# Folding rows h and h+128 on VectorE before a Fourier transform on TensorE, with ScalarE taking the square sums

## The chip, the cores and the metric

The kernel runs on the eight cores of one Trainium2 chip. Each core works on one image of the batch and the cores exchange nothing. The metric is the device time of the slowest core, in microseconds, as the median of several runs.

## The reference

The input x is (8, 256, 256, 64). Two layers follow each other, each with a residual:

```python
x = x + silu(spectral(gn(x), fw0, fw1) + gn(x) @ W_res + b_res)   # layer 0, 16 modes each way
x = x + spectral(gn(x), kernel_re, kernel_im)                      # layer 1, 17 columns of modes
```

`gn` normalizes over the image in 32 groups of two channels: it needs the sum and the sum of squares of each group over all pixels. `spectral` is a real two-dimensional Fourier transform of which only the low frequencies are kept (up to 16 up and down in height, 16 or 17 in width), a 64x64 complex matrix per kept frequency, and the inverse transform. A height frequency kx needs the sums over h of x times cos and sin of 2 pi kx h / 256.

## The kernel before

All is float32. Each core holds its image in on-chip memory as `x` (128 partitions, 64 channels, J = 2, 256 columns): partition h and j together give the image row h + 128 j. There are three stages, one after the other on each engine's queue: `forward0` (load x, transform it, statistics), `pixels0` (mix of layer 0, inverse transform, residual product, silu, add, and with it the transform of the result for layer 1), `pixels1` (mix of layer 1, inverse, add, store).

**The transform along height.** `Forward.tensor` (L188) takes a unit of 512 columns in two halves (`a`), each through a stationary matrix `rows_h` of 64 columns (`RP`): 17 cosines and 16 sines, 33 rows (`FR`) and padding. The halves go to partitions 0 to 63 and 64 to 127 of one sum bank. The contraction over 256 rows is two matmuls of 128 rows (`j`), so four matmuls a unit; the profile records two instructions for each. An engine copies the bank to `rows` (L890 in this stage), `Forward.turn` (L197) transposes it in four pieces, and VectorE copies the wanted columns into `u` (`keep`, L930). Two buffers each for the sums, the rows and the transposed rows tie these together. The transform of the width (`column_transform`, L284) starts when all units are kept.

**The tile loop of pixels0.** The image is finished in 32 tiles of 8 columns. For tile n: TensorE forms the residual product (`residual`, L857) and adds the inverse rows (L772), ScalarE applies silu in place (L908), VectorE adds to x (L950). The sums `z` are double buffered: the residual of tile n waits for the add of tile n-2. Tiles 0 to 15 also carry one inverse transform each (L745, L754, L759). When tiles 0 to 15 are added, the left half of the image is whole and its 8 units of 8 channels are transformed during the loop, one behind each odd tile from 17 on (`units_at`); the 8 units of the right half follow the loop (`units_after`). A unit is, on TensorE: its four matmuls, then the transposes of the unit before; on ScalarE: the copy of the rows and the squares of two channel groups of four (L897); on VectorE: the squares of the other two (L939) and the copy-out of the unit before.

**The transfers of pixels0.** SyncE issues them in order: the pixels of tile n (512 KB, three buffers) when tile n-3 is done, then, behind tile 18, a wait for the last inverse transform and the first 1 MB of layer 1's weights, behind tile 20 the table of the width transform, behind tiles 27 and 29 two more weights, and behind the loop four. Seventeen such weights are used by the mix of layer 1 (L569), which has eight buffers; the ninth load waits for the first weight to be used.

**The last stage.** For each of 32 banks of two channels, TensorE forms column sums (L1004), ScalarE rounds them (L1030) and an exact split is completed by one subtraction-like sum: by VectorE from the bank itself (L1057) where `by_dve[m]`, else by GpSimd (L1050) from a copy that ScalarE makes (L1029). GpSimd also repeats the stationary matrices, one operation for two banks (L678). TensorE then forms the rows (L1018), VectorE adds them to x (L1067) and SyncE stores the bank (512 KB, L993).

Of the kernel before, what the change touches and what calls it, by code (L numbers as in the profile page):

```python
# [20 lines left out]
P = 128  # L21
# [9 lines left out]
FR = 2 * KX - 1  # L31
# [15 lines left out]
CC = 4  # L47
# [36 lines left out]

def tables():
# [6 lines left out]
    rows[:, :FR] = np.concatenate([c, s[:, 1:]], 1)  # L92
# [77 lines left out]
class Forward:  # L170
# [20 lines left out]

    def turn(self, pe, n):
# [12 lines left out]
    def by_block(self, n):  # L205

        return self.tr(n).rearrange("p (i a r) -> p i a r", a=2, r=RP)[:, :, :, 0:FR]
# [70 lines left out]
def column_transform(nc, lay, sp, u, tab, kx):  # L278

    cols = slice(kx % PER_BANK * 2 * lay.KYR, (kx % PER_BANK + 1) * 2 * lay.KYR)  # L280
    rows = [(kx, 0)] + ([(KX - 1 + kx, 1)] if kx else [])
# [81 lines left out]
def forward0(nc, d, lay, t, k, x, spec, ss, weights, banks, temp):  # L363

    raw = {"inv_h": k["a_inv_h"], "inv_w": temp.sb("raw_inv_w", [YR, W])}
    hi, masked = temp.sb("hi", [P, 2, H], F32R), temp.sb("masked", [P, 2, H])
# [27 lines left out]
    def gpsimd(pool):  # L394
# [8 lines left out]
        for i, (name, lo) in enumerate(lows):  # L403
            q = raw[name].shape[0]
            pool.wait_ge(high, i + 1)
            nc.gpsimd.tensor_scalar(masked[0:q, i], hi[0:q, i].bitcast(F32), lo, None, ALU.mult).then_inc(split, 1)
        for i, (name, lo) in enumerate(lows):
            q = raw[name].shape[0]
            pool.wait_ge(split, i + 1)
            nc.gpsimd.tensor_tensor(k[name][:], masked[0:q, i], raw[name][:], ALU.add).then_inc(tables_split, 1)  # L410
# [33 lines left out]
    def vector(dve):  # L444
        def keep(n):
            dve.wait_ge(F.turned, n + 1)
            src = F.by_block(n).rearrange("p (c v) a r -> p v c a r", v=V)
            for v in range(V):
                to = u[v][:, :, CC * n:CC * (n + 1)].rearrange("p r (a c) -> p c a r", a=2)
# [331 lines left out]
def pixels0(nc, d, t, k, x, u, rows, squares, wide, cols_w1, spec, ss, G, xt, weights0, weights, spectrum0, banks, mix_args):  # L781
# [18 lines left out]
    W1_AT = {2 * QT + 2: 0, 3 * QT + 3: 1, 3 * QT + 5: 2}  # L800
# [17 lines left out]

    def half_image(eng, n):
        eng.wait_ge(added, HALF * (place(n)[0] + 1))  # L820

    def sync(sync):
        mix.sync(sync)
        for n in range(TILES):
# [5 lines left out]
            if n in W1_AT:  # L830
                if W1_AT[n] == 0:
                    G.all_done(sync)
                weights.load(sync, W1_AT[n])
            if n == 2 * QT + 4:
                sync.dma_start(cols_w1, d["cols_w1"]).then_inc(cols_in, 16)
        sync.wait_ge(pixels, TILES)
        for r in range(len(W1_AT), weights.early):
            weights.load(sync, r)

    def tensor(pe):  # L840
        def unit(n):
            v, c = place(n)
            half_image(pe, n)
            F.tensor(pe, n, lambda a, j: x[:, c + UC // 2 * a:c + UC // 2 * (a + 1), j, v * P:(v + 1) * P])
# [42 lines left out]
    def scalar(act):  # L887
        def unit(n):
            F.ready_to_copy(act, n)
            nc.scalar.activation(rows[:, n % 2], F.pd(n), ACT.Copy).then_inc(F.copied, 1)  # L890
            half_image(act, n)
            for i in range(0, UG, 2):
                count = UG // 2 * n + i // 2
# [316 lines left out]
```

## Time and profile before

| | |
|---|---|
| median of 3 runs | 371.56 us (370.13 to 371.84) |
| profiled execution | 370.36 us, span of its slowest core 368.6 us |
| spans of the eight cores | 362.5 to 368.6 us |
| TensorE busy / weight loads | 296.8 / 217.4 us |
| VectorE, ScalarE, GpSimd busy | 191.0, 177.5, 62.0 us |
| DMA | 86.40 MB, mean 234 GB/s |

All rows are of the slowest core of one profiled execution; L12 is line 12 of the kernel. A busy time is what the instructions took, added without counting an overlap twice. Starts are counted from the first instruction.

### The profile page before, as it was taken

The page shows a single profiled execution, that of the slowest core. Times are in us where ns is not written, and L with a number is a line of the kernel's source. Part 1 is how long each engine was busy: PE and PEld are TensorE (multiplying, and loading weights), DVE is VectorE, ACT ScalarE, POOL GpSimd, SP SyncE. Part 2 cuts the span into 40 slices and gives each one's busy share as a digit, 9 for nine tenths or more (in the row PEclk, how much of TensorE's full clock was granted, in tenths as well). Part 3 has the DMA queues.
Part 4 walks back from the last instruction along what each step waited for, and adds up shares of the span by engine and source line. Part 5 has one row for each costly group of instructions (what it writes and reads, how often), then busy time and mean ns, then how long its engine had stood idle before and what let it go on. Part 6 is the DMA issues. An engine that isn't in the chain of part 4 may idle for free. (4 is left out here: it accounts for less than half of the span.)

```text
span 368.6 us, 7379 instructions; the slowest of 8 cores (362.5 to 368.6 us)
## 1 busy us (share of the span) xinstructions
PE 296.8 (81%) x2984; PEld 217.4 (59%) x2984; DVE 191.0 (52%) x426; ACT 177.5 (48%) x328; POOL 62.0 (17%) x91
## 2 busy tenths in 40 slices
PE   0687787977664899999989999999976656879972
PEld 0122232856663898999866776633856545657750
DVE  0233333353320873767654655677354322699993
ACT  1476677042210864565555655577332212776750
POOL 0000400200000302222000000000200000998860
PEclk9999999978897655999999999999989989585565
DMA  7999999979994003556483467191038991289997
GB/s 156 307 350 333 345 353 341 335 284 302 327 329 160 2 0 119 205 190 218 152 325 122 171 229 285 36 372 52 3 116 285 327 373 51 115 354 360 345 351 300
DMA packets 17774, 86.40 MB, mean 234 GB/s; under 512 B 2432, under 2 KB 3148, under 8 KB 11468
## 3 DMA queue, kind: packets, MB, share of 16 engines
q1 hardware_dynamic: 16704, 85.21, 66.7%
q10 hardware_dynamic: 1036, 0.71, 0.9%
q8 instruction: 24, 0.39, 0.5%
q14 instruction: 10, 0.08, 0.1%
HBM read 69.14 MB, written 16.78 MB: 233 GB/s over the span
## 5 line engine op out<-in xcount | busy, mean ns | idle before, releaser
L188 PE MATMUL k_banks<-k_x,k_rows_h 128*64 128x512 f32 x256 | 63.7, 619 | 22.1 <-DMA k_x<-in_x 22.1
L857 PE MATMUL k_banks<-k_wscaled,p_xt 128*128 128x128 f32 x512 | 70.0, 291 | 1.1 <-DMA p_xt<-in_xt 1.0
L857 PEld LDWEIGHTS k_banks<-k_wscaled,p_xt 128*128 128x128 f32 x512 | 65.6, 204 | 3.2 <-issue 2.2
L950 DVE TENSOR_TENSOR k_x<-k_x,k_banks 128x1024 f32<-128x1024 f32 x32 | 39.1, 1221 | 40.2 <-ACT k_banks L908 40.2
L908 ACT ACTIVATE k_banks<-k_banks 128x1024 f32<-128x1024 f32 x32 | 32.3, 1008 | 39.4 <-PE k_banks L772 39.4
L188 PEld LDWEIGHTS k_banks<-k_x,k_rows_h 128*64 128x64 f32 x256 | 15.9, 138 | 50.2 <-issue 32.6
L440 ACT ACTIVATE first_squares<-k_x 128x1024 bf16<-128x1024 f32 x32 | 33.5, 1048 | 19.7 <-DMA k_x<-in_x 19.7
L1067 DVE TENSOR_TENSOR k_x<-k_x,k_banks 128x1024 f32<-128x1024 f32 x32 | 37.8, 1216 | 4.2 <-PE k_banks L1018 4.1
L1018 PE MATMUL k_banks<-p_g,k_inv_h 102*128 102x512 f32 x64 | 32.4, 602 | 5.2 <-DVE k_x L1067 3.6
L455 DVE COPY w_rows<-k_banks 128x512 f32<-128x512 f32 x16 | 11.1, 692 | 45.6 <-PE k_banks L188 45.6
L569 PE MATMUL k_banks<-w_ring,m_xw_xw 128*32 128x128 f32 (+2 forms) x540 | 20.1, 296 | 12.7 <-issue 10.6
L1050 POOL TENSOR_TENSOR p_g<-p_raw,p_hi 102x512 fp32r<-102x512 f32 x21 | 26.8, 1282 | 5.4 <-ACT p_hi L1030 5.3
L569 PEld LDWEIGHTS k_banks<-w_ring,m_xw_xw 128*32 128x32 f32 (+1 forms) x540 | 18.0, 122 | 14.2 <-issue 11.4
L772 PE MATMUL k_banks<-p_g,k_inv_h 102*128 102x512 f32 x64 | 24.2, 461 | 0.9 <-DVE p_g L759 0.8
L759 DVE TENSOR_TENSOR p_g<-k_banks,p_g 102x512 fp32r<-102x512 f32 x32 | 21.6, 686 | 3.8 <-ACT p_g L754 3.8
L754 ACT ACTIVATE p_g<-k_banks,k_lo 102x512 fp32r<-102x512 f32 x32 | 21.5, 686 | 3.4 <-PE k_banks L745 3.3
L1030 ACT ACTIVATE p_hi<-k_banks,k_lo 102x512 fp32r<-102x512 f32 x32 | 21.7, 686 | 2.4 <-PE k_banks L1004 1.7
L569 PE MATMUL k_banks<-w_ring,m_xw 128*32 128x128 f32 (+2 forms) x432 | 16.3, 297 | 7.8 <-issue 5.4
L678 POOL CAST p_repeats<-p_y 102x408 fp32r<-102x408 f32 x16 | 14.3, 901 | 47.1 <-DVE p_y L602 47.1
L641 DVE TENSOR_SCALAR m_xw_xw<-f_spec,k_st 128x17 f32<-128x17 f32 x68 | 11.1, 235 | 19.0 <-PE k_banks L569 19.0
L1018 PEld LDWEIGHTS k_banks<-p_g,k_inv_h 102*128 102x128 f32 x64 | 14.7, 285 | 10.5 <-issue 8.5
L1004 PEld LDWEIGHTS k_banks<-k_inv_w,p_repeats 102*102 102x102 f32 x64 | 16.0, 257 | 8.2 <-POOL p_repeats L678 2.5
(99 smaller groups left out, 385.8 us busy)
## 6 DMA issues: line engine op xcount, KB each, us to landing
w_ring<-in_w SPq DMA_DIRECT2D x27, 1024.0 KB, 12.8
k_x<-in_x SPq DMA_DIRECT2D x16, 1024.0 KB, 30.3
p_xt<-in_xt SPq DMA_DIRECT2D x32, 512.0 KB, 3.8
out<-k_x SPq DMA_DIRECT2D x32, 512.0 KB, 4.5
late_ring<-in_w SPq DMA_DIRECT2D x4, 1024.0 KB, 12.2
m_w<-in_w SPq DMA_DIRECT2D x2, 1024.0 KB, 12.1
first_raw_sel<-in_sel ACTq DMA_DIRECT2D x1, 310.0 KB
f_cols<-in_cols_w SPq DMA_DIRECT2D x1, 136.0 KB, 6.4
```

The source lines that it names most:

```text
L188: mm = self.nc.tensor.matmul(self.pd(n)[RP * a:RP * (a + 1)], self.k["rows_h"][:, j * RP:(j + 1) * RP], src(a, j), start=(j == 0), stop=(j ...
L440: nc.scalar.activation(squares[:, g % 2], x[:, CG * g:CG * (g + 1)].rearrange("p c j w -> p (c j w)"), ACT.Square, accum_out=ss[:, 0, g:g ...
L569: mm = nc.tensor.matmul(self.sums(n)[QUADRANT * g:QUADRANT * g + rows, first * C:(first + len(modes)) * C], self.xw[at][:, sign, kx * PAIR ...
L759: self.nc.vector.tensor_tensor(self.to(m), self.sums(m), self.to(m).bitcast(F32), ALU.add).then_inc(self.done, 1)
L772: return self.nc.tensor.matmul(z, self.k["inv_h"][:, j * P:(j + 1) * P], self.g[half][:, i], start=False, stop=True, skip_group_check=True)
L857: nc.tensor.matmul(by_column[:, :, 2 * i:2 * i + 2], xt[:, slot(n), (i * J + j) * P:(i * J + j + 1) * P], k["wscaled"][:].rearrange("p (o ...
L908: nc.scalar.activation(here, here, ACT.Silu).then_inc(silu, 1)
L950: nc.vector.tensor_tensor(here, here, z[:, n % 2].rearrange("p j (c w) -> p j c w", w=WB), ALU.add).then_inc(added, 1)
L1018: mm = nc.tensor.matmul(z[:, m % 2, j], k["inv_h"][:, j * P:(j + 1) * P], g[:, m % RING], start=True, stop=True, skip_group_check=True)
L1030: nc.scalar.activation(hi[:, m % RING], sums(m), ACT.Copy, scale=k["lo"][0:SPLITS * IR, 1:2]).then_inc(high, 1)
L1050: nc.gpsimd.tensor_tensor(g[:, m % RING], raw[:, m % RING], hi[:, m % RING].bitcast(F32), ALU.add).then_inc(done_p, 1)
L1067: nc.vector.tensor_tensor(here, here, z[:, n % 2].rearrange("p j (c w) -> p c j w", w=W), ALU.add).then_inc(added, 1)
```

## The change

1. The rows of the transform are ordered by the parity of kx: even kx in columns 0 to 16 of `rows_h`, odd kx in columns 32 to 47 (`row_of`); `FR` becomes 34, one of them empty. For even kx the factors at h and h+128 are equal, for odd kx opposite.
2. In `pixels0`, 12 of 16 units (0 to 7, 9, 11, 13, 15) are folded: VectorE writes x(h) + x(h+128) and x(h) - x(h+128), 1024 elements a partition each, and TensorE transforms each by 32 stationary columns, with a contraction of 128 rows and not 256. Four matmuls of 512 columns remain, on the four 32-column tiles of the array, writing four different quarters of the bank. The fold of unit i's sum stands behind VectorE's add of tile 15+2i, that of its difference behind tile 16+2i; behind the loop both folds stand ahead of the unit before. The even buffer is free when the even matmuls have read it, the odd one when the unit is done.
3. In the folded units ScalarE takes all four square sums (unit 15: two), two behind the unit's tile and two behind the next, and behind the loop after the next unit's copy.
4. The fold buffer lies where a weight buffer was. The weight load behind tile 18 and its wait go; the width table is loaded there; loads stand behind tiles 27 and 29, four behind the loop, and the seventh waits until all units are transformed. The other buffers of the stage move.
5. In the last stage VectorE completes banks 0 to 3 and then each fourth (6, 10, ... 30), 11 in all as before, and not each third.
6. In `forward0` GpSimd's table split uses one buffer and runs the two tables after each other.

```diff
+def row_of(kx, part):
+    return kx // 2 + (part * (KX // 2) if kx % 2 == 0 else KX + part * (KX // 2))
...
+    def tensor_folded(self, pe, n, folded, used):
+        if n >= self.BUFS:
+            pe.wait_ge(self.copied, n - self.BUFS + 1)
+        for parity in range(2):
+            folded.wait(pe, n, parity)
+            for a in range(2):
+                at, col = RP * a + RP // 2 * parity, RP // 2 * parity
+                mm = self.nc.tensor.matmul(self.pd(n)[at:at + RP // 2], self.k["rows_h"][:, col:col + RP // 2], folded.half(parity, a),
+                                           start=True, stop=True, skip_group_check=True)
+            mm.then_inc((used, self.summed)[parity], 1)
...
+    def make(self, dve, n, parity, summed):
+        i = self.units.index(n)
+        x0, x1 = self.source(n)
+        if i and parity:
+            dve.wait_ge(summed, self.units[i - 1] + 1)
+        elif i:
+            dve.wait_ge(self.used, i)
+        self.nc.vector.tensor_tensor(self.buffers[:, parity], x0, x1, (ALU.add, ALU.subtract)[parity]).then_inc(self.made[parity], 1)
...
-    W1_AT = {2 * QT + 2: 0, 3 * QT + 3: 1, 3 * QT + 5: 2}
+    W1_AT = {3 * QT + 3: 0, 3 * QT + 5: 1}
+    folds_at = {2 * QT + 2 * i + parity - 1: (i, parity) for i in range(QT) for parity in range(2)}
...
+    def squares_of(n, scalar):
+        mine = range(UG) if n in folded.units and n < UNITS - 1 else range(0, UG, 2)
+        return [i for i in range(UG) if (i in mine) == scalar]
...
-                if W1_AT[n] == 0:
-                    G.all_done(sync)
                 weights.load(sync, W1_AT[n])
-            if n == 2 * QT + 4:
+            if n == 2 * QT + 2:
                 sync.dma_start(cols_w1, d["cols_w1"]).then_inc(cols_in, 16)
         sync.wait_ge(pixels, TILES)
-        for r in range(len(W1_AT), weights.early):
+        for r in range(len(W1_AT), weights.early - 1):
             weights.load(sync, r)
+        sync.wait_ge(F.summed, UNITS)
+        weights.load(sync, weights.early - 1)
...
             if n in units_at:
-                unit(units_at[n])
+                copy_rows(units_at[n])
+                square(units_at[n], slice(0, 2))
+            elif n - 1 in units_at:
+                square(units_at[n - 1], slice(2, UG))
         for n in units_after:
-            unit(n)
+            copy_rows(n)
+            square(n - 1, slice(2, UG))
+            square(n, slice(0, 2))
...
         for n in units_after:
+            if n + 1 in folded.units:
+                fold(n + 1, 0)
+                fold(n + 1, 1)
             unit(n)
...
-    by_dve = [m % 3 == 0 for m in range(BANKS)]
+    by_dve = [m < PG or m % PG == 2 for m in range(BANKS)]
```

## Rows read from the trace of the kernel before

**Rows 1.** The page, part 1: busy time, share of the span, instructions.

```profile
PE 296.8 (81%) x2984; PEld 217.4 (59%) x2984; DVE 191.0 (52%) x426; ACT 177.5 (48%) x328; POOL 62.0 (17%) x91
```

**Rows 2.** Windows of the slowest core: busy us of each engine, clock, DMA share, GB/s.

```profile
195.00:205.00 10.00, 10.00 (x71) 7.13 (x68) 6.77 (x13) 6.01 (x13) 0.00 (x0) 1.00 0.46 159
250.00:255.00 5.00, 5.00 (x26) 1.81 (x24) 3.62 (x11) 3.63 (x10) 0.00 (x0) 1.00 0.03 13
275.00:280.00 5.00, 5.00 (x164) 4.80 (x160) 2.76 (x15) 1.96 (x5) 0.00 (x0) 0.88 0.53 180
290.00:300.00 10.00, 4.01 (x130) 3.53 (x133) 2.41 (x13) 1.58 (x4) 0.00 (x0) 1.00 1.01 333
```

**Rows 3.** Timeline, two tiles and unit 2: start us, duration us, engine, line, operation.

```profile
200.17 1.22 DVE L950 TENSOR_TENSOR k_x<-k_x,k_banks 128x1024 f32<-128x1024 f32 x1 [1.74 <-ACT k_banks L908]
...
201.28 1.94 PE L188 MATMUL k_banks<-k_x,k_rows_h 128*64 128x512 f32 x8
...
202.19 0.14 PEld L188 LDWEIGHTS k_banks<-k_x,k_rows_h 128*64 128x64 f32 x2 [0.29 <-issue]
202.42 1.22 DVE L950 TENSOR_TENSOR k_x<-k_x,k_banks 128x1024 f32<-128x1024 f32 x1 [1.03 <-ACT k_banks L908]
...
203.14 0.66 PE L197 MATMUL k_banks<-k_ident,f_rows 128*128 128x128 f32 x4
```

**Rows 4.** Groups by form, whole span: busy us, mean ns, idle before.

```profile
L939 DVE SCALAR_TENSOR_TENSOR f_squares<-k_x 128x512 bf16<-128x512 f32 x32 | 20.7, 685 | 0.0
...
L569 PE MATMUL k_banks<-w_ring,m_xw_xw 128*32 128x128 f32 x420 | 18.8, 312 | 9.7 <-issue 7.6 <-DVE m_xw_xw L641 2.1
...
L930 DVE COPY f_u<-k_banks 128x264 f32<-128x264 f32 x16 | 9.9, 619 | 4.8 <-PE k_banks L197 4.6
```

**Rows 5.** Timeline behind the loop, units 8 to 15.

```profile
240.51 0.60 ACT L890 ACTIVATE f_rows<-k_banks 128x512 f32<-128x512 f32 x1 [0.64 <-PE k_banks L188]
...
241.01 0.62 ACT L897 ACTIVATE f_squares<-k_x 128x512 bf16<-128x512 f32 x1
...
257.69 0.60 ACT L890 ACTIVATE f_rows<-k_banks 128x512 f32<-128x512 f32 x1 [0.64 <-PE k_banks L188]
...
259.69 2.52 PE L284 MATMUL k_banks<-f_cols,f_u 128*64 128x68 f32 x39 [0.69 <-DVE f_u L930]
```

**Rows 6.** Timeline around tile 18, SyncE and VectorE; then the waits of the loop.

```profile
183.59 0.33 SPq L475 DMA_DIRECT2D w_ring<-in_w  x1
...
184.37 2.58 SPq L829 DMA_DIRECT2D p_xt<-in_xt  x2
...
192.00 1.22 DVE L950 TENSOR_TENSOR k_x<-k_x,k_banks 128x1024 f32<-128x1024 f32 x1 [1.88 <-ACT k_banks L908]
...
195.46 1.22 DVE L950 TENSOR_TENSOR k_x<-k_x,k_banks 128x1024 f32<-128x1024 f32 x1 [2.25 <-ACT k_banks L908]
...
PE k_banks L857 <- DMA p_xt<-in_xt: 1.0, 1, 1.0
```

**Rows 7.** Timeline, start of the last stage.

```profile
317.63 1.22 PE L1018 MATMUL k_banks<-p_g,k_inv_h 102*128 102x512 f32 x2 [0.48 <-POOL p_g L1050]
...
320.96 2.50 DVE L1067 TENSOR_TENSOR k_x<-k_x,k_banks 128x1024 f32<-128x1024 f32 x2 [0.85 <-PE k_banks L1018]
...
323.98 3.48 DVE L1067 TENSOR_TENSOR k_x<-k_x,k_banks 128x1024 f32<-128x1024 f32 x3
```

**Rows 8.** Last stage: a window of it, and the stores of all of it.

```profile
340.00:345.00 5.00, 4.89 (x16) 3.88 (x15) 4.75 (x7) 3.61 (x7) 4.25 (x5) 0.50 1.02 343
...
L993 SPq DMA_DIRECT2D out<-k_x x32: 332/332/348, 318.0 to 362.6; - x32
...
DMA to landing us min/median/max: 2.7/4.5/5.6
```

**Rows 9.** The chain that ended last: start us, duration us, what.

```profile
341.97 1.19 PE k_banks L1018 x2
...
346.30 1.19 PE k_banks L1018 x2
```

More of the change, by code:

```diff
@@ L30 @@
 KX = 17
-FR = 2 * KX - 1
+FR = 2 * KX
 IR = 2 * KX
@@ L91, in tables @@
     rows = np.zeros((H, RP))
-    rows[:, :FR] = np.concatenate([c, s[:, 1:]], 1)
+    for kx in range(KX):
+        for part, t in enumerate((c, s)[:1 + (kx > 0)]):
+            parity, i = divmod(row_of(kx, part), KX)
+            rows[:, parity * RP // 2 + i] = t[:, kx]
     out["rows_h"] = rows.reshape(J, P, RP).transpose(1, 0, 2).reshape(P, J * RP)
@@ L280, in column_transform @@
     cols = slice(kx % PER_BANK * 2 * lay.KYR, (kx % PER_BANK + 1) * 2 * lay.KYR)
-    rows = [(kx, 0)] + ([(KX - 1 + kx, 1)] if kx else [])
+    rows = [(row_of(kx, part), part) for part in range(1 + (kx > 0))]
     terms = [(row, t, v) for row, t in rows for v in range(V)]
@@ L778, in ahead, with pixels0 @@
     return [Inverse.PASS + n] if n < Inverse.PASS else []
-def pixels0(nc, d, t, k, x, u, rows, squares, wide, cols_w1, spec, ss, G, xt, weights0, weights, spectrum0, banks, mix_args):
+def pixels0(nc, d, t, k, x, u, rows, folds, squares, wide, cols_w1, spec, ss, G, xt, weights0, weights, spectrum0, banks, mix_args):
     XT = xt.shape[1]
@@ L817, in group, with squares_before @@
         return x[:, CG * g:CG * (g + 1), :, v * P:(v + 1) * P].rearrange("p c j w -> p (c j) w"), ss[:, v, g:g + 1]
+    def squares_of(n, scalar):
+        mine = range(UG) if n in folded.units and n < UNITS - 1 else range(0, UG, 2)
+        return [i for i in range(UG) if (i in mine) == scalar]
+    def squares_before(n, scalar):
+        return sum(len(squares_of(m, scalar)) for m in range(n))
     def half_image(eng, n):
         eng.wait_ge(added, HALF * (place(n)[0] + 1))
+    folded = Folded(nc, t, folds, [n for n in range(UNITS) if n < QT or n % 2],
+                    lambda n: [x[:, place(n)[1]:place(n)[1] + UC, j, place(n)[0] * P:(place(n)[0] + 1) * P] for j in range(J)])
     def sync(sync):
@@ L843, in unit @@
             half_image(pe, n)
-            F.tensor(pe, n, lambda a, j: x[:, c + UC // 2 * a:c + UC // 2 * (a + 1), j, v * P:(v + 1) * P])
+            if n in folded.units:
+                F.tensor_folded(pe, n, folded, folded.used)
+            else:
+                F.tensor(pe, n, lambda a, j: x[:, c + UC // 2 * a:c + UC // 2 * (a + 1), j, v * P:(v + 1) * P])
             if n:
@@ L887, in scalar, with copy_rows, square @@
     def scalar(act):
-        def unit(n):
+        def copy_rows(n):
             F.ready_to_copy(act, n)
             nc.scalar.activation(rows[:, n % 2], F.pd(n), ACT.Copy).then_inc(F.copied, 1)
+        def square(n, part):
             half_image(act, n)
-            for i in range(0, UG, 2):
-                count = UG // 2 * n + i // 2
+            for count, i in list(enumerate(squares_of(n, True), squares_before(n, True)))[part]:
                 if count >= 2:
@@ L929, in keep, with fold @@
             dve.wait_ge(F.turned, n + 1)
-            nc.vector.tensor_copy(u[v][:, :, c:c + UC].rearrange("p r (a c) -> p c a r", a=2), F.by_block(n)).then_inc(F.kept, 1)
+            nc.vector.tensor_copy(u[v][:, :, c:c + UC].rearrange("p (q r) (a c) -> p c a q r", q=2, a=2), F.by_block(n)).then_inc(F.kept, 1)
+        def fold(n, parity):
+            half_image(dve, n)
+            folded.make(dve, n, parity, F.summed)
         def unit(n):
             half_image(dve, n)
-            for i in range(1, UG, 2):
-                count = UG // 2 * n + i // 2
+            for count, i in enumerate(squares_of(n, False), squares_before(n, False)):
                 if count >= 2:
@@ L1143, in build @@
             first = forward0(nc, d, L0, a, k, x, spec0[:], ss, weights0, banks, p)
-        second = pixels0(nc, d, c, k, x, (u0, u1), rows1, squares, wide1, cols_w1[:], spec1[:], ss, G0, G0.xt, weights0, weights1,
+        second = pixels0(nc, d, c, k, x, (u0, u1), rows1, folds, squares, wide1, cols_w1[:], spec1[:], ss, G0, G0.xt, weights0, weights1,
                          first.spectrum, banks, (spec0[:], xw0, *sets0))
```

49 lines of the change are left out of this document (33 added, 16 removed).

## The prediction, made before the changed kernel was run

> **What bounds the kernel now.** I read the page's first part for the shares, the windows of the slowest core for the stages, then the timeline inside each stretch that the change touches. TensorE leads with 81% of the span [rows 1], but that average hides four regimes [rows 2]. In the tile loop (shown 195 to 205 us) TensorE is busy all the time at full clock, 2.4 GHz, with VectorE and ScalarE at 6 to 7 tenths: the loop is TensorE's. In the eight units after the loop (250 to 255 us) TensorE is still full, ScalarE and VectorE stand at 7 tenths. In the mix of layer 1 TensorE packs 164 instructions into 5 us at first, then waits for weights with the DMA at 100% (290 to 300 us). Its stream restarts when the first of the 17 rows is mixed, so whatever delays the start of that mix delays its end as much: time won or lost before 270 us is kept whole. In the last stage four resources are near their limit together [rows 8]: TensorE busy at half clock (1.2 GHz), VectorE 95%, DMA 100%, GpSimd 85%.
>
> **The loop's eight units (0 to 7).** The order on each engine decides. On tile n TensorE does residual and rows, ScalarE the silu, VectorE the add, and the change puts the second fold of unit i behind the add of tile 16+2i, while TensorE starts unit i right after the rows of tile 17+2i. In today's trace that is the pair around 200 us [rows 3]: VectorE's add of the even tile starts at 200.17, TensorE's unit at 201.28. The unit has four steps of two 64-column matmuls side by side, a step taking 0.43 us (0.47 the first); weights load one step ahead, for the last one at 202.19, and the transposes begin at 203.14, 1.86 us after the unit's start: three steps, and 0.52 us from the start of the last. The folded unit has half the moving columns: two steps if all four 32-column tiles are fed at once.
>
> Are they? Instructions 128 columns wide, a quarter of 512, take 312 ns each in the mix [rows 4], yet 164 TensorE instructions are through in 5 us, one per 30 ns [rows 2]. A 512-column record's step of 0.43 us is 0.107 us per 128 columns; 107/30 is 3.5 at once, mostly on 32-column tiles. So four together is possible, saving two steps, 0.87 us a unit.
>
> But the fold of the odd rows must be there. Its price: VectorE's two-operand operation on 512 elements from SBUF takes 685 ns [rows 4], 533 at 0.96 GHz plus 152; for 1024 that is 1.22 us, the same as the add that has that size [rows 3]. An instruction follows the one before 1.14 us after its start, so the second fold runs 201.31 to 202.53. With 0.1 us allowed for the semaphore TensorE begins the odd half 1.35 us into the unit. The even half (fold issued a tile earlier, VectorE's idle time before each add, 1.0 to 1.7 us, covers it) has run its two steps by 0.9, so TensorE idles 0.4 us, then needs two more steps, the first again 0.47: the transposes begin at 1.35 + 0.47 + 0.52 = 2.34 us instead of 1.86. The fold does not shorten the unit, it lengthens it by 0.48 us, and everything behind it in TensorE's queue (the transposes of unit i-1, the next residual) moves along. Nothing gives this back, as TensorE was full. 8 x 0.48 = **+3.8 us**. Bounds: a fold without fixed cost, 1.07 us, gives 0.33 a unit, +2.6; one that costs twice the 512-element row, 1.37, gives 0.63, +5.0. In the loop ScalarE's two more squares (2 x 0.61 us) and VectorE's folds in place of squares (2.28 for 1.22) fit in their idle time: ScalarE then works some 5.3 of 7.4 us, VectorE 5.4. A silu can come 0.1 to 0.4 us late, which the double-buffered sums allow.
>
> **The eight units behind the loop (8 to 15).** Here the cover is thin. ScalarE copies a unit in 0.50 us and takes a square sum in 0.61, with 0.1 at the end of a group [rows 5]. Today it does 8 copies and 16 squares in 8 x 2.455 us (TensorE's pace: 240.51 to 257.69 in seven units). After: units 9, 11, 13 give it four squares each, and two of unit 7 hang over: 24 squares. Up to the last copy stand 7 copies, 22 squares and the gaps: 3.5 + 13.4 + 0.7 = 17.6 us, where today 257.69 - 240.51 = 17.2 pass, most of its waits included. So ScalarE becomes the bound just where TensorE gets shorter. VectorE has in two units folds 2.28, squares 1.22, two copies out 1.25 [rows 4] = 4.75 us against 4.91, no gain there either, and its odd fold again comes about 0.2 us behind the second even step. The last rows copy feeds the last transposes and the last copy out, for which the column transform waits (259.69, 0.69 idle). Stepping through the queues, the transform starts 1.1 us later with the 0.48 of unit 7 already counted above: **+0.6 us**. Bounds: -0.8 if ScalarE kept up and TensorE had 0.2 us from each of four folded units; +1.5 if one square pair more fell behind the last copy.
>
> The row order costs nothing: the copies out take 272 instead of 264 elements (+0.02 us, covered by the wait for transposes), and the column transform has as many matmuls.
>
> **Weights and tables.** Today SyncE, behind tile 18's transfer, waits until VectorE has ended the inverse transforms, loads 1 MB at 183.59 and only then issues the next two tiles [rows 6]. Tile 19 arrives late: TensorE waits 1.0 us for it, and from add to add it is 3.46 us (192.00 to 195.46) where two tiles without a unit between them are 2.25 apart [rows 3]. The change drops that load and wait; the 136 KB table that takes their place is an eighth of the bytes. **-1.2 us**; that is all there is on this core, so the bounds are 0 and -1.2. The loads at tiles 27 and 29 stay as they are. Seven weights are still there for the mix: four go out at 236 behind the loop, and the last, issued at about 258 when the last unit is summed, has an idle DMA queue and the whole column transform ahead of the mix. Cost nothing; uncovered it would be a 1 MB load, about 3 us at 333 GB/s [rows 2]. The moved buffers and GpSimd's one buffer for the two table products (its work there lies under the input load, with nothing waiting before the first mix) are free.
>
> **The last stage.** Banks 1 and 2 are summed by GpSimd today, behind its own repeats; TensorE's row matmul at 317.63 waits 0.48 us for one of them, and VectorE's add behind it [rows 7]. By the change VectorE sums banks 0 to 3 (a 512-element operation each, some 0.69 us [rows 4]), so adds 1 to 3 follow VectorE and a half-clock TensorE, one per 1.2 us. The first store goes at 318.0, and adds 2 to 5 end today at 322.2, 323.5, 325.2, 326.3; stepping it through I get 320.9, 322.1, 323.9, 325.1, a lead of 1.2 us. From there the DMA is full at 1.44 us a store (44.6 us for 31) [rows 8] and passes the lead on. **-1.2 us**. Later VectorE has 5.57 us of work in four banks instead of 4.35 in three (1.39 for 1.45 each), hidden by the DMA's 1.44. Bounds: 0, if half-clock TensorE eats the lead, and -2.9: a store lands 2.7 us behind its issue at best and 5.6 at worst, which is all the backlog there is to win.
>
> **Sum.** 3.8 + 0.6 - 1.2 - 1.2 = +2.0 us. The profiled run took 370.36 us, its span 368.6, 1.8 outside; the median is 371.56, and the difference is laid on it: **373.6 us**. What this kernel's measurement can tell from no change is 0.5%, 1.9 us.
>
> **Rivals.**
> *The folds come in time (faster).* If the odd fold were ready when TensorE reaches the unit, two steps go: the loop wins 8 x 0.87 = 7.0. With the tail's +0.6 and the two gains: 0.6 - 7.0 - 1.2 - 1.2 = -8.8, 362.8 us. All of it needs the fold 1.35 us earlier relative to TensorE; from 0.48 us earlier on, the loop starts to win. For it: the four-way rate above. Against it: the order in time of [rows 3]. The Trainium skill ("TensorEngine Tiling (Array Packing)", Theoretical Speedup) gives up to 4x for 32 columns and up to 2x for 64, which speaks for this rival's time; the same page (PSUM Bottleneck) warns that the copies out may then bound, which speaks for the +0.6 of the tail.
> *The gains balance the loss (no change).* The cheap fold (+2.6), the tail's +0.6, the stall -1.2 and the whole backlog -2.9: -0.9, 370.7 us. For it: the DMA has idle time only in the ramp, which is where the change works. Against it: no row shows an operation of VectorE without its fixed cost.
> *The last stage gives nothing (slower yet).* TensorE at half clock needs 4.33 us for three banks, 1.44 each [rows 9], and may hold the pace whatever VectorE does; tail at its worst: 3.8 + 1.5 - 1.2 = +4.1, 375.7 us. Against it: in the ramp GpSimd is late too.
> *The gaps in the loop lower TensorE's clock.* Today a wait of 1.0 us in the loop [rows 6] leaves it at 1.00, so waits of 0.4 should. At half clock the eight units alone would add 8 x 1.8 us. The Trainium skill ("TensorE: Matmul & The Clock Gate", Part 1) has idling lower the clock; by it this would come out above 385, and the trace so far speaks against it.
>
> **Chances and range.** Forecast 0.48 (own range 371.9 to 375.5); folds in time 0.10; balance 0.22; last stage gives nothing 0.17; clock or else 0.03. Slower by over 0.5% (above 373.4): over half of the forecast's chance and all of the third and fourth, 0.47. Faster (below 369.7): the first rival and a third of the balance, with part of the rest, 0.19. Same 0.34. Bounds added up: 2.6 - 0.8 - 1.2 - 2.9 = -2.3 and 5.0 + 1.5 = +6.5; all at once is unlikely above, so 369.0 to 377.0, leaving out the first rival and the last.
>
> **What would show it.** In the profile after: in the loop TensorE idle about 0.4 us before the odd half with VectorE's fold as releaser, and two tiles with a unit taking 7.4 us instead of 2 x 2.25 + 2.46 = 6.96; no wait for the tile's transfer; ScalarE above 95% between units 8 and 15; the fourth store 4.1 us behind the first instead of 5.5. The forecast fails if the odd half starts with the even one, if the tail runs shorter than 8 x 2.455 us, or if the last stage shortens by over 2 us.

## The result and the profile after

The changed kernel takes 372.67 us (median of 21 runs), the kernel before 371.25 us beside it (21 runs); ratio 1.0038, 95% interval 1.0022 to 1.0055: 1.4 us slower, real but under the 0.5% that stood for "the same". Timed again with the last experiments, the ratio was 1.0034 (1.0008 to 1.0060). The forecast was +2.0 us. Executions in which the cores of one die ran longer at a lower granted clock (one of the changed kernel took 391.2 us) are left out of all ratios and, in the experiments, of the times and means too.

The page of the slowest core (371.3 us; the profiled executions differ by a few us in their slowest core, so stages are compared below and not spans), in the lines that answer to [rows 1]:

```profile
span 371.3 us, 7438 instructions; the slowest of 8 cores (359.5 to 371.3 us)
...
PE 295.4 (80%) x2984; PEld 214.0 (58%) x2984; DVE 204.4 (55%) x406; ACT 190.7 (51%) x372; POOL 62.1 (17%) x91
...
ACT  1466577142211865656467676799242210788740
...
PEclk9999999989698657999999999999899988669655
```

TensorE's busy time fell by 1.4 us only, between two different cores, though the folded units stream half the columns. The group of their matmuls shows why:

```profile
L208 PE MATMUL k_banks<-folds_folds,k_rows_h 128*32 128x512 f32 x96 | 23.4, 605 | 2.0 <-DVE folds_folds L245 2.0
```

That is 1.95 us for each of 12 units, and an unfolded unit took 1.94 [rows 3]: the halves overlap too little to save busy time. ScalarE shows 9 in the slices behind the loop.

Stage by stage, means over eight cores and two profiled executions of each kernel, worked out from the first and last starts of the lines that bound a stage (in the loop after, in the tail and, but for one effect below, in the column transform, one core stays within 0.1 us of another). The copy-out itself, 0.7 us, stands in no row:

```
us                                         before   after   difference
start to last inverse transform (L803)     179.1    179.4      +0.3
to last add (tile 31, L1018)                54.2     56.1      +1.9
to last copy-out (L995), the tail           21.8     21.9      +0.1
column transform to first mix matmul        13.3     14.2      +0.8
first to last matmul of the mix             36.3     36.1      -0.2
to the first store                           8.7      8.3      -0.4
first store to end of span                  51.1     50.1      -1.0
```

**The loop.** Its timeline at a unit, core 4, answers to [rows 3]:

```profile
213.57 1.22 DVE L1018 TENSOR_TENSOR k_x<-k_x,k_banks 128x1024 f32<-128x1024 f32 x1 [1.53 <-ACT k_banks L968]
...
214.68 1.05 PE L208 MATMUL k_banks<-folds_folds,k_rows_h 128*32 128x512 f32 x4
214.71 1.22 DVE L245 TENSOR_TENSOR folds_folds<-k_x 128x1024 f32<-128x1024 f32 x1
...
215.97 1.05 PE L208 MATMUL k_banks<-folds_folds,k_rows_h 128*32 128x512 f32 x4 [0.25 <-DVE folds_folds L245]
...
216.96 0.66 PE L217 MATMUL k_banks<-k_ident,f_rows 128*128 128x128 f32 x4
...
222.06 1.05 PE L208 MATMUL k_banks<-folds_folds,k_rows_h 128*32 128x512 f32 x4
```

The even half starts at 214.68 with its first matmuls, VectorE's second fold starts 0.03 us later behind its add and ends at 215.93; the odd half starts at 215.97, 1.29 us into the unit, and the transposes at 216.96, 2.28 us into it (2.34 forecast, 1.86 before). TensorE idles 0.25 us before the odd half, where 0.4 was forecast, as the even half lasts 1.05 us and not 0.9. The next unit comes at 222.06: 7.38 us for two tiles, 7.4 forecast. All 24 folds, and who waited for them (us, times):

```profile
L245 DVE TENSOR_TENSOR folds_folds<-k_x x24: 1202/1214/1218, 182.5 to 255.4; 128x1024 f32<-128x1024 f32 x24
...
  PEld k_banks L208: 11.1, 12
  PE k_banks L208: 2.0, 8
```

The weights of the odd half wait in all twelve folded units (PEld is the weight load), the matmuls themselves in the eight of the loop, 0.25 us each. A fold takes 1.21 us, 1.22 forecast. No core waits for tile 19's pixels any more.

**The tail and the column transform**, answering to [rows 5]:

```profile
242.15 1.65 PE L208 MATMUL k_banks<-folds_folds,k_rows_h 128*32 128x512 f32 x8
...
243.73 0.66 PE L217 MATMUL k_banks<-k_ident,f_rows 128*128 128x128 f32 x4
...
244.63 0.58 ACT L949 ACTIVATE f_rows<-k_banks 128x512 f32<-128x512 f32 x1
...
249.25 0.59 ACT L949 ACTIVATE f_rows<-k_banks 128x512 f32<-128x512 f32 x1
...
258.51 0.60 ACT L949 ACTIVATE f_rows<-k_banks 128x512 f32<-128x512 f32 x1
...
259.17 0.65 PE L217 MATMUL k_banks<-k_ident,f_rows 128*128 128x128 f32 x4 [0.91 <-ACT f_rows L949]
...
260.53 3.68 PE L329 MATMUL k_banks<-f_cols,f_u 128*64 128x68 f32 x31 [0.71 <-DVE f_u L995]
```

A folded unit goes from start to transposes in 1.58 us (242.15 to 243.73), but ScalarE sets the pace: its copies at 244.63 and 249.25 are two units apart by 4.62 us. The last copy, at 258.51, is 16.84 us behind that of unit 8 in the mean of the cores (17.6 forecast, 17.2 before) and keeps the last transposes waiting for 0.91 us. Then comes what was not foreseen. The windows from the tail on (columns as in [rows 2]):

```profile
244.00:248.00 4.00, 4.00 (x24) 1.34 (x22) 3.98 (x7) 4.00 (x14) 0.00 (x0) 1.00 1.01 279
258.00:260.00 2.00, 0.91 (x7) 0.44 (x5) 2.00 (x7) 2.00 (x7) 0.00 (x0) 1.00 0.45 70
260.00:262.00 2.00, 1.47 (x14) 1.47 (x15) 1.17 (x5) 1.62 (x3) 0.00 (x0) 0.66 0.94 385
262.00:264.00 2.00, 2.00 (x20) 2.00 (x19) 0.00 (x0) 0.00 (x0) 0.00 (x0) 0.50 0.21 82
264.00:266.00 2.00, 2.00 (x30) 1.93 (x28) 0.00 (x0) 0.00 (x0) 0.00 (x0) 0.99 0.00 0
```

TensorE, at the 2.4 GHz level through the tail, drops to the 1.2 GHz level at about 261 us, behind the two gaps of 0.91 and 0.71 us, and the column transform takes 15.0 us instead of 13.3 (1.6 more, unrounded). In this execution cores 0, 1 and 4 show it, in a second one cores 0, 1, 5, 6 and 7; in two executions of the kernel before none of sixteen. The Trainium skill ("TensorE: Matmul & The Clock Gate", Part 1) has idling bring the lower clock. The rows agree for these eight cores, at 1.6 us each; the other eight had the same two gaps and kept the upper level.

**The last stage.** VectorE's operations and the stores, answering to [rows 7, 8]:

```profile
318.06 2.03 DVE L1132 TENSOR_TENSOR p_g<-k_banks,p_hi 102x512 fp32r<-102x512 f32 x3 [0.97 <-ACT p_hi L1105]
320.07 1.22 DVE L1142 TENSOR_TENSOR k_x<-k_x,k_banks 128x1024 f32<-128x1024 f32 x1
...
321.81 2.34 DVE L1142 TENSOR_TENSOR k_x<-k_x,k_banks 128x1024 f32<-128x1024 f32 x2
324.39 1.22 DVE L1142 TENSOR_TENSOR k_x<-k_x,k_banks 128x1024 f32<-128x1024 f32 x1 [0.24 <-PE k_banks L1093]
...
326.13 2.34 DVE L1142 TENSOR_TENSOR k_x<-k_x,k_banks 128x1024 f32<-128x1024 f32 x2
```
```profile
L1068 SPq DMA_DIRECT2D out<-k_x x32: 332/332/348, 321.3 to 363.6; - x32
...
DMA to landing us min/median/max: 2.7/6.3/7.5
```

VectorE's sums for banks 0 to 2 go in one run, adds 1 and 2 follow each other from 321.81. In the mean of the cores the fourth store is issued 4.1 us behind the first, as forecast, where it was 5.5. From the first store to the last it is 42.3 us on this core; in the mean of the cores it was 44.5 before and is 41.5 after. But a store now lands up to 7.5 us behind its issue on this core (5.6 in [rows 8]): the DMA is the limit, as forecast, and of 3 us won in issuing the stores 1.0 remains at the end.

### The profile page after: what moved, and what is told of

It is laid out like the page before. It is cut to its first block and busy times, and to the rows that moved or that the text cites. A ratio compares the mean times of both kernels' runs of the same rounds, so it can differ in the third digit from the quotient of the medians.

```text
span 371.3 us, 7438 instructions; the slowest of 8 cores (359.5 to 371.3 us)
## 1 busy us (share of the span) xinstructions
PE 295.4 (80%) x2984; PEld 214.0 (58%) x2984; DVE 204.4 (55%) x406; ACT 190.7 (51%) x372; POOL 62.1 (17%) x91
## 5 line engine op out<-in xcount | busy, mean ns | idle before, releaser
L916 PE MATMUL k_banks<-k_wscaled,p_xt 128*128 128x128 f32 x512 | 68.2, 287 | 0.1
L916 PEld LDWEIGHTS k_banks<-k_wscaled,p_xt 128*128 128x128 f32 x512 | 64.1, 200 | 1.9 <-issue 0.8
L196 PE MATMUL k_banks<-k_x,k_rows_h 128*64 128x512 f32 x160 | 40.7, 634 | 23.1 <-DMA k_x<-in_x 23.1
L1093 PE MATMUL k_banks<-p_g,k_inv_h 102*128 102x512 f32 x64 | 31.7, 591 | 4.8 <-DVE k_x L1142 2.9
L196 PEld LDWEIGHTS k_banks<-k_x,k_rows_h 128*64 128x64 f32 x160 | 10.4, 142 | 40.6 <-issue 23.4
L957 ACT ACTIVATE f_squares<-k_x 128x512 bf16<-128x512 f32 x54 | 33.3, 624 | 0.0
L613 PE MATMUL k_banks<-w_ring,m_xw_xw 128*32 128x128 f32 (+1 forms) x540 | 19.5, 289 | 12.3 <-issue 10.2
L245 DVE TENSOR_TENSOR folds_folds<-k_x 128x1024 f32<-128x1024 f32 x24 | 28.8, 1213 | 0.0
L613 PEld LDWEIGHTS k_banks<-w_ring,m_xw_xw 128*32 128x32 f32 (+1 forms) x540 | 17.2, 118 | 14.0 <-issue 11.0
L208 PE MATMUL k_banks<-folds_folds,k_rows_h 128*32 128x512 f32 x96 | 23.4, 605 | 2.0 <-DVE folds_folds L245 2.0
L816 PE MATMUL k_banks<-p_g,k_inv_h 102*128 102x512 f32 x64 | 23.8, 454 | 0.9 <-DVE p_g L803 0.8
L722 POOL CAST p_repeats<-p_y 102x408 fp32r<-102x408 f32 x16 | 14.3, 913 | 48.1 <-DVE p_y L646 48.1
```

The costliest lines, as they stand in the source:

```text
L196: mm = self.nc.tensor.matmul(self.pd(n)[RP * a:RP * (a + 1)], self.k["rows_h"][:, j * RP:(j + 1) * RP], src(a, j), start=(j == 0), stop=(j ...
L245: self.nc.vector.tensor_tensor(self.buffers[:, parity], x0, x1, (ALU.add, ALU.subtract)[parity]).then_inc(self.made[parity], 1)
L613: mm = nc.tensor.matmul(self.sums(n)[QUADRANT * g:QUADRANT * g + rows, first * C:(first + len(modes)) * C], self.xw[at][:, sign, kx * PAIR ...
L816: return self.nc.tensor.matmul(z, self.k["inv_h"][:, j * P:(j + 1) * P], self.g[half][:, i], start=False, stop=True, skip_group_check=True)
L916: nc.tensor.matmul(by_column[:, :, 2 * i:2 * i + 2], xt[:, slot(n), (i * J + j) * P:(i * J + j + 1) * P], k["wscaled"][:].rearrange("p (o ...
L957: nc.scalar.activation(squares[:, 0, count % 2].rearrange("p (c w) -> p c w", w=P), src, ACT.Square, accum_out=total).then_inc(squared_a, 1)
```

## The experiments

All but the last were timed in turns with the kernel before, in five rounds. The first four ran in one group, the next four in another, the last four in a third; across groups each is compared by its difference to the kernel before beside it. "Mean of the cores" is worked out from the eight spans of each timed run and moves less than the slowest core does; "loop", "tail" and "column transform" are the stages of the table, in the mean of the cores of one profile.

**Two parts alone.** The kernel before, with the last stage's pattern only:

```diff
-    by_dve = [m % 3 == 0 for m in range(BANKS)]
+    by_dve = [m < PG or m % PG == 2 for m in range(BANKS)]
```

> The kernel before with one part of the change: in the last stage VectorE completes banks 0 to 3 and then each fourth. Theory (the step of the prediction that gave -1.2 us): the first ten stores come 1.2 us earlier and the DMA, full from then on, passes it on; first store to end of span 50.1 us instead of 51.3 in the mean of the cores, total -1.2 us (ratio 0.997). Rival (the last stage gives nothing, TensorE at half clock holds the pace): 0 us. Second rival (all of the backlog is won): -2.9 us.

Measured: ratio 0.9990 (0.9962 to 1.0019), mean of the cores 364.2 against 365.0 (error 0.3). In the profile first store to end is 49.9 us where it was 51.1, so the stage gains what was expected. The mean of the cores shows 0.8 of it; the ratio alone could not tell it from nothing. The time from the mix to the first store is as before, 8.7 us: the 0.4 us that the changed kernel wins there is not this pattern's.

And the load behind tile 18:

```diff
-    W1_AT = {2 * QT + 2: 0, 3 * QT + 3: 1, 3 * QT + 5: 2}
+    W1_AT = {3 * QT + 3: 0, 3 * QT + 5: 1}
...
-                if W1_AT[n] == 0:
-                    G.all_done(sync)
...
-            if n == 2 * QT + 4:
+            if n == 2 * QT + 2:
```

> The kernel before with one other part: the weight load behind tile 18 and its wait are gone, the width table is loaded there, the first weight goes behind tile 27, the second behind tile 29, the others behind the loop. Theory: TensorE's wait for tile 19's pixels (0.3 to 1.6 us by core, 1.2 us with the restart on the slowest) disappears: last inverse split to last add 53.1 us on every core instead of 54.35 in the mean, total -1.2 us (ratio 0.997). Rival (the wait is made good later by the weights or is not the slowest core's): 0.

Measured: ratio 1.0007 (0.9981 to 1.0033), mean of the cores 364.5 against 365.0 (error 0.4). In the profile the loop takes 53.1 us on every core: the wait is gone (1.1 us in the mean). The interval of the ratio leaves out the 1.2 us that were expected (0.997): the slowest core's time did not follow, and the mean of the cores shows 0.5. Where the rest was given back stays open; the mix was longer than in the first profile of before (36.6 for 35.9), but in a second one of the same kernel it is 36.7.

**The folds earlier.** Both folds behind the add of tile 15+2i:

```diff
-    folds_at = {2 * QT + 2 * i + parity - 1: (i, parity) for i in range(QT) for parity in range(2)}
+    folds_at = {2 * QT + 2 * i - 1: i for i in range(QT)}
...
-                fold(*folds_at[n])
+                fold(folds_at[n], 0)
+                fold(folds_at[n], 1)
```

> The changed kernel with both folds of a loop unit behind the add of tile 15+2i, where only the first stood. Theory (TensorE waits for the second fold and nothing else keeps the four 32-column matmuls apart): VectorE's 1.5 us of idle time ahead of the next add take the fold, TensorE's unit goes from 2.28 us to about 1.0 from its start to its transposes, two tiles with a unit from 7.38 to 6.1 us, last inverse split to last add from 56.1 to some 47, total 9 to 10 us below the changed kernel, 362 to 364 us. Rival 1 (the 32-column matmuls run two at a time): the wait of 0.4 us goes and no more, 3.3 us below the changed kernel, 369.5. Rival 2 (ScalarE or VectorE becomes the loop's bound at 6.4 us or more a pair): 6 to 7 us below.

Measured: 363.46 us, ratio 0.9831 (0.9791 to 0.9870); against the changed kernel's 1.0038 some 7.7 us less. The loop takes 48.1 us for 56.1. Its timeline, core 2:

```profile
204.46 1.06 PE L208 MATMUL k_banks<-folds_folds,k_rows_h 128*32 128x512 f32 x8
...
205.45 0.66 PE L217 MATMUL k_banks<-k_ident,f_rows 128*128 128x128 f32 x4
205.60 1.22 DVE L1018 TENSOR_TENSOR k_x<-k_x,k_banks 128x1024 f32<-128x1024 f32 x1 [1.01 <-ACT k_banks L968]
...
207.23 2.33 DVE L245 TENSOR_TENSOR folds_folds<-k_x 128x1024 f32<-128x1024 f32 x2
...
209.48 1.21 DVE L1018 TENSOR_TENSOR k_x<-k_x,k_banks 128x1024 f32<-128x1024 f32 x1
...
210.55 1.07 PE L208 MATMUL k_banks<-folds_folds,k_rows_h 128*32 128x512 f32 x8
```

All eight records of a unit run in one block of 1.06 us: the four column tiles work at once. The transposes begin 0.99 us into the unit (205.45 less 204.46), two tiles with a unit take 6.09 us (210.55 less 204.46). VectorE's two folds end at 209.56, its next add starts at 209.48: its idle time there is used up, and it delays TensorE by nothing. Seven units at 1.29 us less make 9.0; 8.0 came, as a faster loop now waits for the pixels of a tile on some cores (1.5 us on core 2). Rival 1 is out by the time. Rival 2, whose 6 to 7 us the ratio's interval just reaches, is out by the trace: two tiles take less than its 6.4 us, and TensorE, not ScalarE or VectorE, sets the pace.

**The folds later.** Both folds behind the add of tile 16+2i:

```diff
+    folds_at = {2 * QT + 2 * i: i for i in range(QT)}
```

> The changed kernel with both folds of a loop unit behind the add of tile 16+2i, where only the second stood: the same work, the wait for it made longer. Theory: the even half now starts at 1.26 us into the unit and the odd half at 2.4, transposes at 3.4 instead of 2.28, 1.1 us a unit, 8 to 9 us above the changed kernel, 381 us. Rival (the unit's length comes from the matmuls themselves, or TensorE's waits are taken up elsewhere in the loop): within 2 us of the changed kernel.

Measured: 380.69 us, ratio 1.0291 (1.0256 to 1.0325), loop 65.3 us. Core 1:

```profile
219.23 2.35 DVE L245 TENSOR_TENSOR folds_folds<-k_x 128x1024 f32<-128x1024 f32 x2
...
220.60 2.10 PE L208 MATMUL k_banks<-folds_folds,k_rows_h 128*32 128x512 f32 x8 [1.32 <-DVE folds_folds L245]
...
221.64 0.14 PEld L208 LDWEIGHTS k_banks<-folds_folds,k_rows_h 128*32 128x32 f32 x4 [0.90 <-DVE folds_folds L245]
...
222.62 0.66 PE L217 MATMUL k_banks<-k_ident,f_rows 128*128 128x128 f32 x4
```

The two halves run one behind the other again, the second's weights waiting for the second fold (221.64). So the same work placed a tile earlier or later moves the kernel by 17 us by the ratios (the loop by 17.2), and the changed kernel lies between.

**The tail's folds alone** (units 9, 11, 13, 15):

```diff
-    folded = Folded(nc, t, folds, [n for n in range(UNITS) if n < QT or n % 2],
+    folded = Folded(nc, t, folds, [n for n in range(QT, UNITS) if n % 2],
```

No fold stands in the loop any more, and the square sums follow: two on ScalarE and two on VectorE in a unit that is not folded.

> The changed kernel with the fold taken out of the loop's eight units; units 9, 11, 13 and 15 stay folded. Theory (the changed kernel's loop loses 0.42 us a unit to the wait for the second fold): last inverse split to last add goes from 56.1 back to 53.1 us, unit 7 gives another 0.4, total 3.4 us below the changed kernel, 1 to 2 us below the kernel before. Rival (the loop's cost in the changed kernel is ScalarE's extra squares or the moved loads and not the wait): less than 1 us below the changed kernel.

Measured: 368.90 us, ratio 0.9944 (0.9922 to 0.9966), 3.5 us below the changed kernel by the ratios. The loop is back at 53.2, so the moved loads, which stay, have no part in its 2.9 us. The squares went back together with the folds; that the wait is the cause and not the squares is shown by the runs with the folds earlier and later, which leave the squares as they are. The tail did not gain 0.4 as expected: it took 22.3 us instead of 21.9, and why is not shown.

**The loop's folds alone, early** (behind the add of tile 15+2i, as above):

```diff
-    folded = Folded(nc, t, folds, [n for n in range(UNITS) if n < QT or n % 2],
+    folded = Folded(nc, t, folds, list(range(QT)),
```

> Both folds behind the add of tile 15+2i as in the run with early folds, and the tail's units 8 to 15 not folded, squares two and two. Theory (ScalarE and VectorE, full in the tail, pin its length at 21.4 us whatever TensorE saves): last add to last copy-out 20.9 us, 0.5 us shorter than with the tail folded, no half-clock stretch in the column transform, total equal to or 0.5 us below the early folds, 362.3 us. Rival (the tail's folds save TensorE's 0.29 us a unit and that counts): 1.2 us above the early folds.

Measured: 363.02 us, ratio 0.9788 (0.9763 to 0.9814); against the kernel before, the mean of the cores is the same as with the early folds (-7.2 us, error 0.5 on the difference). Tail 21.8 us, not 20.9: the expectation was wrong. Core 3 shows why:

```profile
228.79 1.06 PE L208 MATMUL k_banks<-folds_folds,k_rows_h 128*32 128x512 f32 x8
...
229.94 1.22 DVE L1018 TENSOR_TENSOR k_x<-k_x,k_banks 128x1024 f32<-128x1024 f32 x1 [1.01 <-ACT k_banks L968]
...
231.22 1.94 PE L196 MATMUL k_banks<-k_x,k_rows_h 128*64 128x512 f32 x8 [0.77 <-DVE k_x L1018]
```

The folded unit 7 (228.79) is done early, but unit 8 waits for the add of tile 31, which ends at 231.16. What unit 7 saves is lost at that wait. With its folds the tail took 21.45, so they are worth 0.3 us, neither side's number.

**Copies ahead of squares** at the end of the tail, on top of the early folds:

```diff
             copy_rows(n)
+            if n == UNITS - 1:
+                square(n - 1, slice(0, 2))
             square(n - 1, slice(2, UG))
-            square(n, slice(0, 2))
+            if n != UNITS - 2:
+                square(n, slice(0, 2))
...
+            if n == last:
+                keep(n - 1)
+                keep(n)
```

> The early folds, and at the end of the tail ScalarE copies unit 15's rows ahead of unit 14's squares, VectorE copies out units 14 and 15 ahead of unit 15's squares. Theory (the last rows copy comes 0.9 us late behind four square sums, and the gap makes TensorE's clock fall in some cores' column transform): last add to last copy-out 20.5 us instead of 21.4, the column transform 13.3 us on every core, total 0.9 to 1.4 us below the early folds, 361.7 us. Rival (the statistics of which the squares are part come late instead and hold the spectrum back): no gain.

Measured: 361.47 us, ratio 0.9742 (0.9714 to 0.9769): the fastest of all, 9.6 us under the kernel before by the ratio, 8.5 in the mean of the cores. Tail 20.4 us for 21.45, column transform 13.3 us on all cores, mean of the cores 1.3 us below the early folds (error 0.6). The tail's 1.0 us stands on every core: the statistics hold nothing back.

**GpSimd makes the second fold** of units 9 to 15, and VectorE takes a square back, on top of the copies ahead of squares:

```diff
+        for n in units_after:
+            if n in folded.units:
+                half_image(pool, n)
+                folded.make(pool, n, 1, F.summed, nc.gpsimd)
...
+            mine = range(UG) if n < QT else (0, 2, 3)
```

> The kernel with the last copies first, and in units 9, 11, 13 and 15 GpSimd makes the second fold, VectorE takes one square sum of units 9, 11, 13, ScalarE three. Theory (in the tail VectorE and ScalarE, 4.63 us of work in two units, are the bound, TensorE needs 4.03): two units take 4.25 us, the tail some 1.4 us less than with copies first, total 360.5 us. Rival (GpSimd's fold of 1024 elements takes over 2.5 us, or slows VectorE, and comes late for TensorE): no gain or up to 2 us worse.

Measured: 367.08 us, ratio 0.9900 (0.9864 to 0.9936), 5.6 us above the copies first, tail 25.0 us instead of 20.4. Core 2:

```profile
229.60 2.37 POOL L245 TENSOR_TENSOR folds_folds<-k_x 128x1024 f32<-128x1024 f32 x1 [56.60 <-DVE k_x L1030]
229.92 3.13 DVE L245 TENSOR_TENSOR folds_folds<-k_x 128x1024 f32<-128x1024 f32 x1
...
234.46 2.37 POOL L245 TENSOR_TENSOR folds_folds<-k_x 128x1024 f32<-128x1024 f32 x1 [2.48 <-PE k_banks L208]
...
234.68 2.69 DVE L1019 SCALAR_TENSOR_TENSOR f_squares<-k_x 128x512 bf16<-128x512 f32 x1
```

GpSimd's fold takes the 2.4 us allowed for it. But VectorE's own fold, 1.21 us elsewhere, takes 3.13, and a square, 0.68 elsewhere, 2.69, each ending some 0.5 to 1.1 us after GpSimd's: they wait for it to end. The rival was right, in its second form (VectorE slowed), and by more than the 2 us it allowed. The Trainium skill ("SBUF — State Buffer", SBUF: two separate sides) says of operations of VectorE with two inputs in that memory that they and those of GpSimd that read it exclude each other for a whole instruction; the rows agree.

**The changed kernel with that order alone** (the diff is that of copies ahead of squares):

> The changed kernel, whose folds stay where they are, with the order at the end of the tail alone: ScalarE copies unit 15's rows ahead of unit 14's squares, VectorE copies out units 14 and 15 ahead of unit 15's squares. Theory (the late rows copy behind ScalarE's backlog costs the changed kernel 1.0 us of tail, and the gap it leaves on TensorE costs 1.7 us more in those cores where the clock falls in the column transform): last add to last copy-out 20.9 us instead of 21.9, column transform 13.3 us on every core, mean of the cores 1.0 to 1.6 us below the changed kernel run beside it. Rival (the clock falls by chance and not by this gap): the tail gains 1.0 but two or three cores again take 15.0 us in the column transform.

Measured: ratio 0.9988 (0.9965 to 1.0011), mean of the cores 364.9 against 366.6 of the changed kernel beside it: 1.7 us less. Tail 21.15 us (0.7 gained, 1.0 expected), column transform 13.3 on all eight cores (14.4 in the mean of the changed kernel's second profile). Core 5, timeline and windows:

```profile
258.56 0.60 ACT L949 ACTIVATE f_rows<-k_banks 128x512 f32<-128x512 f32 x1 [0.30 <-PE k_banks L208]
...
259.32 0.63 PE L217 MATMUL k_banks<-k_ident,f_rows 128*128 128x128 f32 x4 [0.22 <-DVE f_u L998]
...
260.66 2.52 PE L329 MATMUL k_banks<-f_cols,f_u 128*64 128x68 f32 x39 [0.71 <-DVE f_u L998]
```

```profile
258.00:260.00 2.00, 1.73 (x12) 0.84 (x8) 1.82 (x7) 1.70 (x6) 0.00 (x0) 1.00 0.48 57
260.00:262.00 2.00, 1.34 (x22) 1.34 (x23) 1.91 (x6) 1.98 (x7) 0.00 (x0) 1.00 0.75 303
262.00:264.00 2.00, 2.00 (x34) 1.93 (x33) 0.54 (x3) 0.90 (x1) 0.00 (x0) 1.00 0.44 176
```

The gap ahead of the last transposes is 0.22 us, the one of 0.71 is still there, and the clock stays at the upper level. Counted over all profiles, cores with 15 us in the column transform: the changed kernel 8 of 16; other kernels with folded tail and late copy 1 (early folds), 0 (late folds) and 2 (tail alone) of 8 each; copies first 0 of 24; tail not folded 0 of 40; the GpSimd kernel, whose tail has waits of its own, 1 of 8. The GpSimd kernel aside, the fall never came where the last transposes waited 0.22 us or not at all, and the late copy looks like a condition for it. It is not the whole cause: with the early folds that gap is longer, 1.2 us, and the clock fell on one core only; with the late folds the gaps are the changed kernel's and it fell on none. What else decides it is open, and how far the changed kernel's 8 of 16 is chance, too.

**The old pattern in the last stage** of the fastest kernel:

```diff
-    by_dve = [m < PG or m % PG == 2 for m in range(BANKS)]
+    by_dve = [m % 3 == 0 for m in range(BANKS)]
```

> The fastest kernel so far (early folds, last copies first) with the last stage as before the change: VectorE completes each third bank. Theory (the new pattern brings the first stores 1.2 us forward and this is kept): first store to end of span 51.3 us instead of 50.4, mean of the cores and total 1 us above the fastest, 362.5 us. Rival (the gain is given back to the slower draining of stores at the end): no difference.

Measured: 362.36 us, ratio 0.9814 (0.9776 to 0.9852); mean of the cores 7.5 us below before, where the new pattern had 8.5; first store to end 51.25 us for 50.4. The gain of 1.0 us agrees with the forecast, with an error of 0.6; the profile gives 0.8. The time from the mix to the first store, 8.2 us, stays as with the new pattern.

**Both kernels once more**, unaltered:

> The changed kernel once more beside the others on the same chip. Theory: 0.4% above the kernel before; loop 56.1 us and tail 21.9 us on each core as in its first profile; one to three cores with 15.0 us in the column transform. Rival for the last: the clock's fall was that one execution's, no core shows it.

> The kernel before, profiled once more, for the spread between executions of the stages that the change does not touch. Theory: loop with the tile wait 54.3 us, tail 21.8, column transform 13.3 on every core, and the mix of layer 1, whose code is the same in all, some 36.7 us in the mean of the cores as in the experiments, where its first profile had 35.9. Rival (the change or its loads lengthen the mix): 35.9 again.

Measured: the changed kernel 1.0034, mean of the cores +1.7 us (error 0.4), loop 56.1, tail 21.9, column transform 15.0 on five cores. The kernel before: loop 54.0, tail 21.8, column transform 13.3, mix 36.7. So nothing shows that the change lengthens the mix; its 35.9 us in the first profile of before was that execution's.

## Why the prediction came out as it did

- *What bounds each stretch*: right. The loop is TensorE's, and a wait put into its queue comes out whole.
- *The loop, 8 x 0.48 us*: right in place, order and cause, and shown by the folds moved earlier and later. Measured 0.42 a unit (2.28 less 1.86); the semaphore takes 0.04 us and not the 0.1 that I allowed. 53.1 to 56.1 is +3.0 for seven units; the eighth, unit 7, comes 0.4 late in the tail.
- *Four 32-column matmuls at once*: right, but of no use to this kernel, as its halves never meet in the loop. It was read off the mix's rate.
- *The tile wait, -1.2*: the wait was there and went (-1.1 in the mean of the cores). As a term of the total it is not shown: alone it did not shorten the slowest core's time, and the mean of the cores by 0.5 only.
- *The tail, +0.6*: mis-sized. From the last add on it was to lose 1.1 (unit 7's 0.48 counted) and lost 0.1. I charged ScalarE 0.1 us at the end of each group of squares, 4.86 us for two units; back to back it takes 4.62. From unit 8's copy to unit 15's that made 17.6 us, and 16.84 were measured: 0.8 of the 1.0 us. By my own sign the forecast would fail if the tail ran shorter than 8 x 2.455 us, and from unit 7's copy to unit 15's it does: 19.3 us, where it was 19.6. That ScalarE bounds, is always busy and brings the last copy late was right.
- *No loss of clock*: missed, in place. I weighed the loop, whose waits indeed leave the clock at 1.00; it is behind the late last copy, which I had in the sum as 0.6 us, that half the cores lose 1.6 us in the column transform, 0.8 in the mean. It takes the place of most of what the tail did not lose.
- *The last stage, -1.2*: right in cause and size, -1.0 behind the first store (-1.2 with the pattern alone, and +0.8 when it is taken back). Another 0.4 us went ahead of the first store. That was not forecast and is not the pattern's, as the run with the pattern alone (8.7 us) and the one without it (8.2) show; its cause is open.
- *The seventh weight, the row order, GpSimd's table split*: forecast as nothing, and the stages show nothing of them; no run takes them alone.
- *The chances*: the forecast's +2.0 lay just past the 0.5%, the outcome just short of it. That the total came so near is luck in part: two errors of one size and opposite sign (the tail 1.0 too long, the clock's 0.8 left out), in neighbouring stages, cancelled.
- *The rival of folds in time* named 362.8 us and what it would need. Moving one fold by a tile gave 363.5. The saving of 0.87 us a unit is as it said (1.86 less 0.99). That nearness of the total is partly luck, since the tail's error and new waits for pixels sit in it too.

## What to carry to other kernels

Halving an engine's work pays only when the helper's result is there as the engine comes to it: lay both queues side by side in the trace of before and read the distance, here 1.3 us, before writing the change, and put the helper's work into idle time that ends before the other engine comes. When a tail is spread over engines until they are full, look at the order at its end: taking first what the next stage waits for, and the statistics last, won 1 us here, where moving one more operation to GpSimd lost 5.6. Time stages on all cores when a change is near the noise: the slowest core's time showed neither of two gains of about 1 us that the stages show, and the mean of the cores half to three quarters of each, with an error of 0.4 us.

## What the runs showed of the hardware

Four 32-column float32 matmuls of 512 moving columns take 1.06 us together from first start to last end, no more than two of them (1.05). GpSimd's fold in on-chip memory stretched VectorE's two-input operations from 1.21 to 3.13 us and from 0.68 to 2.69. Behind gaps on TensorE of 0.9 and 0.7 us the clock fell to the 1.2 GHz level on 8 of 16 cores of the changed kernel, but on 2 of 16 in two other kernels with the same gaps, and behind gaps of 1.2 and 0.7 us on 1 of 8. With gaps of 0.22 and 0.71 us it fell there on none of 24. A wait of 0.25 us in each of the loop's units left it at the upper level, and the late folds' waits of 1.3 us did too.
